# Attention's output projection as three products of rounded halves, in a fused image tower

### What is the reference?

```python
h = tok(x)                                # 16 images of 256x256: Haar analysis, gates, synthesis
h = h + attn(layernorm(h), W1, b1, Wp, bp)
h = h + ffn(layernorm(h), ...)            # one of 8 experts per image, picked from its last row

def attn(x, W1, b1, Wp, bp):              # 16 heads of 16
    q, k, v = split(x @ W1 + b1)
    w = softmax(causal(q @ k.T / 4))
    a = w @ v                             # [256, 256] per image
    return a @ Wp + bp                    # the projection that is changed
```

### What was edited?

The attention output is held as two rounded parts, ACH and ACL, and the projection's weights too, wpH and wpL. VectorE makes the high part ACH = AU * SC after its reciprocal. GpSimd, behind its first selection, multiplies AU by SC in place once VectorE has read AU, and then subtracts ACH from it to get ACL. TensorE does three matmuls for each one before. The weights are split by VectorE in the synthesis stage, at the third image; the unsplit weights now lie in part of OS. The arena is smaller by 1536 columns.

```diff
-        wp_sb = sb("wp_sb", [P, UPI, E])
+        wpH = sb("wpH", [P, UPI, E], F32R)
+        wpL = sb("wpL", [P, UPI, E], F32R)
-        AC = sb("AC", [P, RING, S])
+        ACH = sb("ACH", [P, RING, S], F32R)
+        ACL = sb("ACL", [P, RING, S], F32R)
+        wp_sb = OS[:, 0:UPI, 1, :]
...
             def normalise(u, n, k):
-                need(pool, s_rc, u - 1)
+                need(pool, s_ach, u - 1)
                 need(pool, s_wp, n - 1)
                 pool.sem_inc(s_turn, 1)
-                pool.tensor_tensor(AC[:, (k - 2) % RING, :], AU[:, k % 2, :], SC[:, k % 2, :], ALU.mult).then_inc(s_ac, 1)
+                au = AU[:, k % 2, :]
+                pool.tensor_tensor(au, au, SC[:, k % 2, :], ALU.mult).then_inc(s_prod, 1)
+                need(pool, s_prod, u - 1)
+                pool.sem_inc(s_turn, 1)
+                pool.tensor_tensor(ACL[:, (k - 2) % RING, :], au, ACH[:, (k - 2) % RING, :], ALU.subtract).then_inc(s_ac, 1)
...
                 if n == 2:
                     dve.wait_ge(s_bvw, 1)
                     tt_(bp_sb[:, :], bp_sb[:, :], S1[:, 0:E], ALU.add).then_inc(s_bpv, 1)
+                    dve.tensor_copy(wpH[:, :, :], wp_sb)
+                    dve.drain()
+                    tt_(wpL[:, :, :], wp_sb, wpH[:, :, :], ALU.subtract).then_inc(s_wps, 1)
...
                     inverse(u, n, k)
                 if odd and unit_ok(u + 1):
                     max_rows(u, k)
+                if unit_ok(u - 2):
+                    product(u, n, k)
                 if unit_ok(v):
                     row_max(v, k + 2, 0)
...
+            def product(u, n, k):
+                need(dve, s_rc, u - 1)
+                need(dve, s_wp, n - 1)
+                tt_(ACH[:, (k - 2) % RING, :], AU[:, k % 2, :], SC[:, k % 2, :], ALU.mult).then_inc(s_ach, 1)
...
                     need(pe, s_ac, n * 2)
+                    if isinstance(u, int) and u == 3:
+                        pe.wait_ge(s_wps, 1)
                     for tt in range(TT):
                         for c in range(UPI):
-                            ins = mm(PM[:, tt * E:(tt + 1) * E],
-                                     AC[:, ((k // 2 - 1) * 2 + c) % RING, tt * P:(tt + 1) * P],
-                                     wp_sb[:, c, :], start=(c == 0), stop=(c == UPI - 1))
+                            ins = three(PM[:, tt * E:(tt + 1) * E], (ACH, ACL), (wpH, wpL),
+                                        lambda a: a[:, ((k // 2 - 1) * 2 + c) % RING, tt * P:(tt + 1) * P],
+                                        lambda w_: w_[:, c, :], start=(c == 0), stop=(c == UPI - 1))
```

More of the change, by code:

```diff
@@ L49 @@
 SYNTH = (2, 2, 2, 3, 3, 4)
-ARENA = 16960
+ARENA = 15424
 WX_W = CH * FF + FT * E + FT + CH
@@ L256, in tower @@
         s_rc = sem("s_rc")
+        s_ach = sem("s_ach")
+        s_prod = sem("s_prod")
         s_ac = sem("s_ac")
+        s_wps = sem("s_wps")
         s_v = sem("s_v")
@@ L572, in _ @@
             sp.dma_start(w1_sb, w1).then_inc(s_wts, 16)
-            sp.dma_start(wp_sb[:, :, :], wp).then_inc(s_wts, 16)
+            sp.dma_start(wp_sb, wp).then_inc(s_wts, 16)
             sp.dma_start(bqk_sb[:, :, :], bqk).then_inc(s_wts, 16)
@@ L1175, in _ @@
             inverse(UNITS + 1, B, UNITS + 1)
+            product(UNITS + 1, B, UNITS + 1)
             ffn_rl(0, 0)
```

### What did one profiled run look like?

One profiled execution on the slowest core, in us unless ns is written; L12 is line 12 of the kernel. 1 busy time (PEld: TensorE's weight loads), 2 busy tenths in 40 slices (PEclk: granted clock), 3 DMA queues, 4 the chain that ended last, 5 costly groups with the idle time before them and its releaser, 6 DMA issues.

```text
span 594.8 us, 13543 instructions
## 1 busy us (share of the span) xinstructions
PE 510.7 (86%) x4494; PEld 425.8 (72%) x4494; DVE 381.4 (64%) x667; ACT 339.0 (57%) x544; POOL 333.4 (56%) x463
## 2 busy tenths in 40 slices
PE   2993888999999999999999997883566789999996
PEld 2692677778777787777877776562466788888885
DVE  6485546667777878777887787563246545665653
ACT  1200233377676776667766774625726558788771
POOL 8020224277777877778777774524365464756760
PEclk9896989999999999999999998987779989999998
DMA  8400023378578676786766855604042334444421
GB/s 247 167 2 0 1 53 63 55 126 129 111 116 128 108 118 112 110 133 107 114 113 106 129 125 104 97 28 169 1 161 90 106 100 144 149 141 159 141 71 36
DMA packets 75347, 62.02 MB, mean 104 GB/s; under 512 B 7296, under 2 KB 70832, under 8 KB 75312
## 3 DMA queue, kind: packets, MB, share of 16 engines
q1 hardware_dynamic: 74464, 61.37, 48.1%
q10 hardware_dynamic: 848, 0.19, 0.2%
HBM read 23.52 MB, written 4.19 MB: 47 GB/s over the span
## 4 chain that ended last, share of the span: by engine, by line
PE 61%; ACT 15%; DVE 9%; issue 8%; POOL 3%; DVEq 2%; ACTq 1%; POOLq 0%
PE PO L1316 6%; PE PM L1201 4%; PE S L1293 4%; PE PM L1396 4%; PE S L1266 4%; PE PM L1203 4%; PE PM L1202 4%; ACT S L823 3%; PE S L1262 3%; PE PO L1228 2%; PE S L1277 2%; PE S L1247 2%; PE S L1282 2%; ACT hN L812 2%; PE S L1297 2%
## 5 line engine op out<-in xcount | busy, mean ns | idle before, releaser
L494 POOL TENSOR_SCALAR_AFFINE_SELECT PT<-PT 128x512 f32<-128x512 f32 x128 | 78.6, 638 | 69.1 <-ACT PT L766 69.1
L766 ACT ACTIVATE PT<-S 128x1536 f32<-128x1536 f32 x64 | 92.7, 1449 | 11.7 <-PE S L1297 10.9
L1064 DVE TENSOR_REDUCE mx<-S 128x4 f32<-128x1024 f32 x64 | 76.8, 1200 | 28.4 <-PE S L1266 28.4
L509 POOL TENSOR_TENSOR wL<-farena,wH 128x1024 fp32r<-128x1024 f32 x16 | 35.3, 2204 | 47.1 <-ACT wH L786 47.1
L1316 PE MATMUL PO<-PT,Va 128*32 128x256 f32 (+1 forms) x1024 | 55.8, 336 | 4.0 <-POOL PT L494 4.0
L452 POOL TENSOR_TENSOR QR<-QF,QB 128x512 f32<-128x512 f32 x32 | 37.1, 1158 | 38.9 <-ACT QB L723 38.6
L1040 DVE RECIPROCAL SC<-SC 128x256 f32<-128x256 f32 x32 | 55.6, 1738 | 0.9 <-DMA SC<-OS 0.8
L1128 DVE TENSOR_TENSOR gL<-S,gH 128x512 fp32r<-128x512 f32 x32 | 22.0, 691 | 52.0 <-ACT gH L827 52.0
L1293 PE MATMUL S<-QK 98*128 98x256 bf16 x256 | 39.6, 278 | 10.4 <-ACT PT L766 10.2
L823 ACT ACTIVATE S<-S,farena 128x256 f32<-128x256 f32 x64 | 25.8, 441 | 39.6 <-PE S L1203 39.6
L1067 DVE TENSOR_REDUCE mx<-S 128x4 f32<-128x512 f32 x64 | 43.5, 679 | 5.4 <-PE S L1282 5.4
(11 more groups left out here) (197 smaller groups left out, 1555.9 us busy)
## 6 DMA issues: line engine op xcount, KB each, us to landing
QK<-QB SPq DMA_DIRECT2D x192, 128.0 KB, 3.9
farena<-in_wx SPq DMA_DIRECT2D x16, 515.0 KB, 3.6
farena<-in_wx SPq DMA_DIRECT2D x16, 512.0 KB, 3.7
hN<-in_x SPq DMA_DIRECT2D x8, 512.0 KB, 9.5
AU<-OS SPq DMA_DIRECT2D x32, 128.0 KB, 3.9
SC<-OS SPq DMA_DIRECT2D x32, 128.0 KB, 3.6
out_h<-farena SPq DMA_DIRECT2D x16, 256.0 KB, 2.2
QK<-mB SPq DMA_DIRECT2D x64, 4.0 KB
```

Source lines behind the costliest of these rows:

```text
L494: pool.affine_select(out=v, in_=v, compare_op=ALU.is_ge, fill=0.0, base=0, pattern=[[0, GH], [1, P]], channel_multiplier=-1).then_inc(s_se ...
L766: nc.scalar.activation(PT[:, g, :], S2[:, :], ACT.Exp, scale=float(D) ** -0.5).then_inc(s_exp, 1)
L1064: dve.tensor_reduce(m[:, 1, :], S1[:, 0:1024].rearrange("p (h q) -> p h q", h=GH), AX, ALU.max).then_inc(s_mx, 1)
```

### What were the times without the change?

| | before |
|---|---|
| median of 3 runs | 596.28 us |
| the profiled execution | 596.58 us, span 594.8 us |
| TensorE busy | 510.7 us (86%) |
| VectorE busy | 381.4 us (64%) |
| ScalarE busy | 339.0 us (57%) |
| GpSimd busy | 333.4 us (56%) |
| share of TensorE in the chain that ended last | 61% |
| the projection's matmuls (L1396) in that chain | 4% |
| GpSimd's product (L484) waiting for the reciprocal, 120 to 345 us | 7.0 us, 12 times |

### What happened to the run time?

Slower: a run takes 1.9% more time than it did.

| | before | after |
|---|---|---|
| median | 596.22 us (4 runs, 595.9 to 597.09) | 607.67 us (4 runs, 605.67 to 609.28) |
| the profiled execution | 596.58 us, span 594.8 us | 605.67 us, span 603.5 us |
| TensorE busy | 510.7 us | 505.1 us |
| VectorE busy | 381.4 us | 398.7 us |
| GpSimd busy | 333.4 us | 359.4 us |

The change makes the kernel slower: the ratio is 1.0188 with an interval of 1.0154 to 1.0222, or 11.45 us between the medians.

A forecast was written before the change was run, and what follows sets the result against it. TensorE was taken as tied to GpSimd's second selection in even slots. Net 0.7 us per image gave 8.4 us, plus 1.1 us synthesis and 0.3 us last slots: 9.8 us, 606.1 us; predicted 606.0 us, range 601 to 610 us.

The forecast's parts named there:

- TensorE's gain: Odd slots: twelve rounded products take about 1.4 us instead of 1.8 us, counted as 0.3 us gained per image.
- The loss of 1.0 us per even slot: Even slots: GpSimd's longer chain delays TensorE's start of the second weighted sum by 1.0 us.
- 0.39 us for VectorE's product: VectorE's 128x256 product, between the reciprocal and GpSimd's product, adds 0.39 us in even slots.
- 0.74 us for the second pass: GpSimd's added second pass takes 0.74 us in even slots.
- 0.1 us for the signal between GpSimd's passes: The semaphore step between GpSimd's two passes adds 0.1 us.
- 0.2 us of slack: GpSimd's selection waited 0.20 us for ScalarE; this is used up and subtracted from the even slot's loss.
- the slack at TensorE: At the second weighted sum in even slots, TensorE and GpSimd are tied, with about 0.1 us to spare.
- The synthesis stage: Rounding the projection's weights, a copy and a subtraction of 128x512, delays the next expansion by about 1.1 us.
- The sum: All terms together: 9.8 us slower, 606.1 us.
- The net of 0.7 us per image: Steady attention: net loss of 0.7 us per image, met in 12 even slots, giving 8.4 us.
- The last slots and the first feed-forward image: End of attention and start of feed-forward: about 0.3 us added.

### Why was the prediction right, and where its account was not?

The prediction was 606.0 us with a range of 601 to 610 us, and the kernel took 607.67 us. The direction, the size and the stage are right. One step of the account was incomplete: it put the whole loss of an even slot on GpSimd and left out the row maxima, a second path by which VectorE's product alone already delays TensorE.

**The main cause.** In every even slot the change puts operations in front of two others that TensorE waits for, with no slack at the first and about 0.2 us at the second. VectorE's product of 0.43 us stands ahead of the row maxima that release TensorE's scores, and GpSimd, which waits for that product, has a second pass of 0.72 us ahead of the selection that releases the second weighted sum. TensorE reaches that sum 0.5 us late by the first path and is held to 1.02 us by the second. Built up in steps, the kernel repeats every 18.03 us per image with only TensorE's three products, 18.64 us with VectorE's product too, 18.63 us when GpSimd also waits for that product, and 19.12 us with the second pass, which is the change; before, it was 18.36 us. Moving only the subtraction of even slots to the end of GpSimd's slot, with all the work kept, gave 18.63 us and 601.35 us in all. Without the second pass, moving only VectorE's product of even slots behind the maxima took the 18.64 us to 18.24 us.

**TensorE's gain: right.** The prediction counted 0.3 us per image for twelve rounded products in place of four float32 matmuls (eight records). Alone they gave 0.33 us per image, and 592.16 us against 596.54 us.

**The loss of 1.0 us per even slot: right in its sum and in the path that ends last, with a second path left out.** The prediction added 0.39 us for VectorE's product, which was to reach TensorE by way of GpSimd, 0.74 us for the second pass and 0.1 us for the signal between GpSimd's passes, less 0.2 us of slack. The second weighted sum started 1.02 us later, and it is GpSimd's selection that releases it: 0.05 us after that selection ended, in the kernel after. Counted from the start of VectorE's chain in the slot, GpSimd's product starts 0.56 us later (3.43 to 3.99 us), the second pass and its signal add 0.91 us, 0.26 us are taken up ahead of the selection, mostly where GpSimd had waited 0.20 us for ScalarE, and 0.19 us by TensorE's own slack. The 0.39 us and the 0.1 us were too small, and the slack at TensorE, which the prediction had seen as about 0.1 us and not subtracted, offset most of that: that the sum came out at 1.0 us is in part luck.

What the prediction had nowhere in its sum is the wait for the row maxima. TensorE's wait for them rose from 0.23 to 0.76 us per image, and the scores behind them started 0.52 us later. It happens whatever GpSimd does: with the product and a single pass of GpSimd the period is already 18.64 us, and it stays so (18.63 us) when that pass also waits for the product. So GpSimd's extra time counts only where it exceeds that delay. The second pass moved the end of the selection by 1.02 us, and 0.49 us of it reached TensorE. The two paths are in parallel and their delays do not add: the longer one, GpSimd's, gives the 1.0 us. By these rows GpSimd's later start is part of it once the second pass is there: 0.56 us earlier the selection would end at about 7.4 us, an estimate, while TensorE is ready at 7.49 us. No run here makes both passes without that wait.

VectorE's product itself was put at 0.39 us and took 0.43 us in even slots. The Trainium skill, on the page "VectorE: DVE Perf Modes", section "The TRN2 errata — SBUF-src ops pay a fixed extra latency per instruction", gives the float32 `tensor_tensor` add as (N+151)/0.96 ns. For 256 columns that is an estimate of 0.42 us; the trace agrees. The signal between GpSimd's two passes took 0.19 us, not 0.1 us.

**The synthesis stage: right.** 1.1 us were forecast for the rounding of the projection's weights at the third image of the synthesis stage; TensorE's wait for the next expansion grew from 0.31 to 1.41 us.

**The sum: short by 1.7 us.** The net of 0.7 us per image was 0.76 us. The prediction took it twelve times, 8.4 us. In the profiled execution the kernel lost 9.5 us from the bias addition in the synthesis stage to the fourteenth addition of a projection, which is 8.4 us without the 1.1 us of the rounding. The last slots and the first feed-forward image were given 0.3 us, and the stretch between the fourteenth and the fifteenth addition grew by 1.9 us. That is the term that was too small. Two terms of it are in the trace. In the slot of unit 30, TensorE's wait for the second selection grew from 1.43 to 2.46 us; GpSimd has the same second pass there, and with a single pass that waits for the product it was 1.57 us. The other is TensorE's clock. The stretches of the kernel before, ahead of the first feed-forward matmuls and over them (us, busy us and instructions of each engine, granted clock, DMA share, GB/s):

```profile
413.00:422.90 9.90, 2.68 (x17) 1.86 (x15) 4.27 (x8) 4.02 (x7) 3.00 (x7) 0.50 0.00 1
422.90:426.80 3.90, 3.90 (x28) 3.78 (x25) 0.00 (x0) 3.52 (x3) 2.14 (x4) 0.75 0.00 0
```

and of the kernel after:

```profile
421.70:431.60 9.90, 2.67 (x17) 1.85 (x16) 4.69 (x9) 4.04 (x7) 2.97 (x7) 0.50 0.00 1
431.60:436.70 5.10, 5.10 (x28) 5.02 (x25) 0.00 (x0) 4.65 (x6) 2.90 (x5) 0.54 0.00 0
```

TensorE was nearly idle before both, at 0.50 of its clock, the 1.2 GHz level. The same matmuls then took 3.84 us before (422.98 to 426.82) and 5.05 us after (431.71 to 436.76), since the 2.4 GHz level came back later. This does not follow the change: in the traces of the five experiments this stretch took from 3.88 us to 5.24 us, and the longest was that of the fastest kernel, with TensorE's part alone. So 1.2 us of this profile's 11.2 us is not shown to belong to the change, and how much of it the medians hold is open.

**What stays open.** With VectorE's product out of the way of the maxima, and a single pass of GpSimd, the kernel still took 18.24 us per image, against 18.03 us without any product. In the steady part of its trace the moved product runs beside GpSimd's operations and takes 0.80 to 0.90 us in even slots, against 0.41 us in the mean where it stands ahead of the maxima. It pushes VectorE's negated maxima back, and TensorE's next scores, which wait for them, start 0.13 to 0.20 us later. That explains most of the 0.21 us by the rows, but no run takes the overlap away. Open too is how the 1.9 us between the two kernels of equal period, 601.35 us with all the work and 599.48 us with a single pass, divide over the other stages and the spread of the runs.

### What carries over to other kernels?

Where several engines work in fixed order, price an added operation at every result that is released behind it in the same slot, not only along the dependency it was added for: here one product delayed TensorE through row maxima that never read it. Two delays on parallel paths that meet on the same engine do not add; the longer one counts, so shortening that one gives back only the difference, 0.49 of 1.0 us here. When work is moved from a bottleneck engine to engines with idle time, look for the place in the slot where they idle: GpSimd's subtraction cost 0.49 us per image ahead of a selection and nothing in the steady part at the end of the slot. And look at what the other engines do at the new place: VectorE's product, moved behind the maxima, ran beside GpSimd's subtraction for the queries and keys and took twice as long.

### What did the runs show of the hardware?

- VectorE and GpSimd slow each other when both work out of SBUF. VectorE's product of two 128x256 tiles took 0.41 us in the mean in the kernel after, with no GpSimd operation on large tiles beside it. Moved behind the maxima, it took 0.80 to 0.90 us where it began inside GpSimd's subtraction of 128x512 for the queries and keys, and 0.49 to 0.60 us inside a pair of GpSimd's selections, which took 1.42 us and not 1.23 us. GpSimd's single product took 0.78 us and up to 0.87 us where VectorE's product was already under way, against 0.73 to 0.74 us in the kernel before. The Trainium skill, page "GPSIMD Engine Reference", section "Specifications", says that GpSimd shares its SBUF interfaces with VectorE, with contention when VectorE's instruction has two SBUF inputs; these times agree.
- In place of a float32 matmul of 128x256, which shows as two records and takes 0.45 us in a row (1.80 us for the four of one projection in the kernel before), three products of rounded halves follow each other every 0.12 us, 0.35 us in all. Both are at the 2.4 GHz level.
- The moment at which TensorE's full clock comes back varies. The same 24 matmuls, behind a stretch in which TensorE was nearly idle, took 3.84 to 5.24 us in the seven traces, 1.4 us apart; the granted clock over them was 0.75 in the kernel before and 0.54 in the kernel after. The Trainium skill, page "TensorE: Matmul & The Clock Gate", section "What's actually happening", describes the two clock levels and the return to the lower one when idle; the granted clock of 0.50 in the idle stretches agrees.
